# Queries and keys projected with features on the partitions and regrouped by head with on-chip DMAs

### What is the reference?

```python
nq   = rms(x @ w_cq, g_qnorm);  ckv = rms(x @ w_ckv, g_kvnorm)      # 96 and 32 features
q    = [nq @ w_dq_nope, rope(nq @ w_dq_rope)]                        # per head 32 + 64
k1   = [ckv @ w_dk_nope, rope(x @ w_krope) / 16, same for all heads]
kw   = [.., rope(..)] of x @ w_wink;  v1 = ckv @ w_dv;  vw = x @ w_winv
ks, vs = keys and values of the 32 tokens with the highest x @ w_imp
a1 = attn(q, k1, v1, causal);  a2 = attn(q, ks, vs);  a3 = attn(q, kw, vw, causal)
out = (g0 * a1 + g1 * a2 + g2 * a3) @ w_proj                         # g: softmax gate per sequence
```

### Which lines change?

Queries and window keys are projected with features on the partitions for four heads at once: a bank holds the first halves of the rotated features of four heads (32 partitions each) in 256 columns, and the second halves in the other 256. The rotation is two products over 128 partitions and 512 columns on VectorE and one sum on GpSimd, which lands in a staging tile. The parts that are not turned go to the same tile by two ScalarE copies. VectorE casts the staging tile to bf16 beside the exact values, and DMAs regroup it by head into `kt`; the shared rotated keys come by a DMA that repeats them. The values of all 16 heads are projected 512 columns at once, one of four pieces in each step. The sequences are taken in pairs, with two sets of latents. Weight preparation is regrouped in nine equal pieces.

```diff
+        rc = {x: sb(f"rc_{x}", [P, 2, T]) for x in "qk"}
+        rs = {x: sb(f"rs_{x}", [P, 2, T]) for x in "qk"}
+        stage = [sb(f"stage{i}", [P, 3, 3, KC]) for i in range(2)]
+        kt = [sb(f"kt{i}", [P, HG, 3, KC]) for i in range(2)]
...
+                def load_shared_keys(b, par):
+                    sp.dma_start(kt[par][0:ROPE, :, K1, :], kr_d[b].unsqueeze(1).to_broadcast([ROPE, HG, KC])).then_inc(kr_in[par], 16)
...
+                def move(par, i, j, which):
+                    sp.dma_start(kt[par][j * HALF:(j + 1) * HALF, i, which, :], stage[par][i * HALF:(i + 1) * HALF, j, which, :]).then_inc(kt_in[par], 16)
+                def move_turned(at):
+                    sp.wait_ge(s["turned_cast"], step(at) + 1)
+                    for j in (UA, UB):
+                        for i in range(HG):
+                            move(at.g % 2, i, j, slice(Q, KW + 1))
+                def move_plain(at):
+                    sp.wait_ge(s["plain_cast"], step(at) + 1)
+                    for i in range(HG):
+                        move(at.g % 2, i, UN, slice(K1, KW + 1))
+                def body(at):
...
+                    if ahead(at):
+                        sp.wait_ge(s["s2_ps"], step(at) + 1)
+                        if g >= 2:
+                            load_shared_keys(seq(at) + 1, g % 2)
+                        load_sel_keys(m)
+                        move_turned(m)
+                        move_plain(m)
+                        sp.wait_ge(s["vbd_ready"], step(at) + 1)
+                        load_sel_values(m)
...
+                def unit(dst, weights, x):
+                    for n, (i, j) in enumerate([(0, 0), (0, 1), (1, 0)]):
+                        last = nc.tensor.matmul(dst, weights[:, i], x[:, j, :], start=(n == 0), stop=(n == 2))
+                    return last
+                def q_unit(at):
...
+                    unit(bank(at, 0)[:, 0:T], w["nt"][:, :, at.g, UA, :], nt[at.par])
+                    unit(bank(at, 0)[:, T:2 * T], w["nt"][:, :, at.g, UB, :], nt[at.par]).then_inc(s["q_ps"], 1)
...
+                def values(dst, par, piece):
+                    which, t = divmod(piece, NT)
+                    x = (nt, xt)[which][par]
                     for n, (i, j) in enumerate([(0, 0), (1, 0), (0, 1)]):
+                        last = nc.tensor.matmul(dst, x[:, j, t * P:(t + 1) * P], w["v"][which][:, i, :], start=(n == 0), stop=(n == 2))
+                    last.then_inc(s["v_ps"], 1)
...
                 def rough(at, u):
+                    k1b, qb, kwb = (rounded(kt[par][0:D, :, n, T:KC]) for n in (K1, Q, KW))
                     if u == 0:
+                        pe.wait_ge(kt_in[par], (same(at) + 1) * (16 * MOVES))
+                        pe.wait_ge(kr_in[par], (seq(at) + 1) * 16)
...
TensorE's step after the change (n: next group, m: the one after it):
+                    scores(at, 0, range(2))
+                    if ahead(at):
+                        q_unit(m)
+                    scores(at, 1, range(2))
+                    if ahead(at):
+                        k_unit(m)
...
+                    if prep(at):
+                        rough(n, 0)
+                    scores(at, 2, range(2))
+                    if prep(at):
+                        rough(n, 1)
+                    if ahead(at):
+                        plain_unit(m)
+                    if prep(at):
+                        rough(n, 2)
+                    scores(at, 3, range(2))
+                    if prep(at):
+                        rough(n, 3)
+                    if ahead(at):
+                        plain_kw_unit(m)
+                    selected_scores(at)
+                    if prep(at):
+                        rough(n, 4)
+                    if not last(at):
+                        value_unit(at)
+                    weigh(at, 0, False)
...
VectorE:
+                def rotate(at, x, u, ready, done, added):
...
+                    src = pj[:, (at.g + u) % 2, :].rearrange("p (j c) -> p j c", j=2)
+                    nc.vector.tensor_tensor(rc[x][:, :, :], src, cos_t, ALU.mult).then_inc(s[done], 1)
+                    nc.vector.tensor_tensor(rs[x][:, :, :], src[:, ::-1, :], sin_t, ALU.mult).then_inc(s[done], 1)
+                def cast_turned(at):
+                    part = stage[at.g % 2][:, UA:UN, Q:KW + 1, :]
...
+                    nc.vector.tensor_copy(rounded(part[:, :, :, T:KC]), part[:, :, :, 0:T]).then_inc(s["turned_cast"], 1)
...
VectorE's step:
+                    if ahead(at):
+                        rotate_q(m)
+                    if not starts(at):
+                        normalise2(before)
+                    if ahead(at):
+                        rotate_k(m)
...
+                    if prep(at):
+                        selected_cast(n)
+                        maxima(n, 0)
+                        maxima(n, 1)
+                    if not starts(at):
+                        normalise13(before)
+                    if prep(at):
+                        maxima(n, 2)
+                    if ahead(at):
+                        cast_turned(m)
+                    if prep(at):
+                        maxima(n, 3)
+                    if ahead(at):
+                        cast_plain(m)
+                    if prep(at):
+                        for part in (4, 5, 6):
+                            maxima(n, part)
...
GpSimd's step: the sums of the rotation stand between the masks (before, after them)
+                    mask(at, 0)
+                    if ahead(at):
+                        add_q(m)
+                    mask(at, 1)
+                    if ahead(at):
+                        add_k(m)
+                    mask(at, 2)
+                    blocks(at)
+                    mask(at, 3)
+                    if not starts(at):
+                        branches(before)
```

More of the change, by code:

```diff
@@ L22 @@
+from collections import namedtuple
 from contextlib import ExitStack
@@ L46 @@
 QR = HG * ROPE
[L47 removed]
+UC = HG * HALF
+KC = T + T // 2
 E1 = 9
@@ L61 @@
 NEG = -1e30
+UA, UB, UN, UK = 0, 1, 2, 3
+W_NT = 0
+W_V1 = W_NT + G * 4 * UC
+W_XT = W_V1 + H * VH
+W_VW = W_XT + G * 3 * UC
+NWALL = W_VW + H * VH
+WCH = 512
 BR1, BR3, BR2 = 0, 1, 2
@@ L184, in mixture @@
         kr = sb("kr", [P, BT, ROPE])
-        krt = [sb(f"krt{i}", [ROPE, BTOK]) for i in range(2)]
+        krt = [sb(f"krt{i}", [ROPE, SPB, KC]) for i in range(2)]
         rmx = sb("rmx", [P, BT])
@@ L887, in stages, with seq, step @@
[L887 to L896, removed]
+        At = namedtuple("At", "half par g")
+        def seq(at):
+            return at.half * 2 + at.par
+        def step(at):
+            return seq(at) * G + at.g
@@ new lines, in same, with nxt, first, last @@
+        def same(at):
+            return seq(at) * 2 + at.g // 2
+        def nxt(at, d=1):
+            g = at.g + d
+            if 0 <= g < G:
+                return At(at.half, at.par, g)
+            if g < 0:
+                return At(at.half, 0, g + G) if at.par else At(at.half - 1, 1, g + G)
+            return At(at.half + 1, 0, g - G) if at.par else At(at.half, 1, g - G)
+        def first(at):
+            return isinstance(at.half, int) and at.half == 0 and at.par == 0
+        def last(at):
+            return isinstance(at.half, int) and at.half == B // 2 - 1 and at.par == 1
@@ new lines, in prep, with ahead, starts, rounded @@
+        def prep(at):
+            return not (last(at) and at.g >= G - 1)
+        def ahead(at):
+            return not (last(at) and at.g >= G - 2)
+        def starts(at):
+            return first(at) and at.g == 0
+        def rounded(x):
+            return x.bitcast(BF16)
+        spread = {"start": (0, 1), "first turned": (2,), "first plain": (3, 4), "second turned": (5, 6, 7), "second plain": (8, 9),
+                  "values": (10, 11), "rough": (12,), "rough 3": (13,), "rough 5": (14, 15)}
@@ L897, in attend, with both @@
         assert [u for us in spread.values() for u in us] == list(range(NS * G))
+        ZERO, ONE = At(0, 0, 0), At(0, 0, 1)
+        END = At(B // 2 - 1, 1, G - 1)
         def loop(eng, body):
[L901 to L904, removed]
+            def both(half):
+                for par in range(2):
+                    for g in range(G):
+                        body(At(half, par, g))
+            both(0)
+            with eng.Fori(1, B // 2 - 1) as half:
+                both(half)
+            both(B // 2 - 1)
@@ L959, in store_selected @@
                                  skt[:, u % RING].rearrange("p q i c -> p q (i c)")).then_inc(sk_out[u % RING], 16)
-                load_latents(0)
-                load_plain_latents(0)
-                load_seq(0)
+                load_seq(0, 0)
+                load_seq(1, 1)
+                for par in range(2):
+                    load_shared_keys(0, par)
                 store_selected(0)
@@ L967, in _ @@
                 sp.wait_ge(sk_out[0], 16)
-                load_sel(0, 0)
```

(226 more changed lines are left out.)

653 lines of the change are left out of this document (227 added, 426 removed).

### What did one profiled run look like?

The page is one execution under the profiler, slowest core; times in us unless marked ns, Lnnn a source line. Parts: engine busy times, 40 slices in busy tenths (PEclk is TensorE's granted clock), DMA queues, the critical chain, the costliest instruction groups (busy, mean ns, idle before and its releaser), DMA issues.

```text
span 1579.6 us, 42212 instructions
## 1 busy us (share of the span) xinstructions
PE 1499.8 (95%) x13034; PEld 1190.4 (75%) x13034; DVE 1259.8 (80%) x4401; ACT 921.5 (58%) x2313; POOL 603.1 (38%) x1000
## 2 busy tenths in 40 slices
PE   4999999999789999999999999999999999999997
PEld 3888888888467777777777777777777777777775
DVE  5675657666778898888888898888888898888883
ACT  4444434443556666666656666666656666666664
POOL 4100000002444455444545454444544454444543
PEclk8999999999999999999999999999999999999999
DMA  5401111010310101010100101010000101010000
GB/s 172 97 25 44 43 44 40 28 38 7 106 41 20 26 12 33 3 32 6 30 17 18 29 6 33 3 32 8 28 17 18 32 5 32 3 32 10 27 11 5
DMA packets 78637, 47.92 MB, mean 30 GB/s; under 512 B 26096, under 2 KB 71664, under 8 KB 78576
## 3 DMA queue, kind: packets, MB, share of 16 engines
q1 hardware_dynamic: 78576, 47.20, 10.8%
HBM read 29.34 MB, written 17.83 MB: 30 GB/s over the span
## 4 chain that ended last, share of the span: by engine, by line
PE 42%; DVE 16%; ACT 11%; issue 5%; POOL 0%; DMA 0%; ACTq 0%; DVEq 0%; POOLq 0%
PE pj L984 7%; PE dn L1134 6%; PE av L1134 6%; ACT qt L1306 5%; DVE qt L1426 5%; DVE kw L1431 5%; PE sc L1107 5%; PE mx L1057 3%; DVE kwb L1421 3%; PE sc L1115 2%; PE sc L1108 2%; PE mx L1150 2%; PE mx L1062 2%; DVE qb L1421 2%; PE mx L1058 2%
## 5 line engine op out<-in xcount | busy, mean ns | idle before, releaser
L1626 POOL TENSOR_SCALAR_AFFINE_SELECT prob<-prob 128x256 f32<-128x256 f32 x512 | 229.6, 472 | 436.2 <-ACT prob L1311 436.2
L1464 DVE CUSTOM_DVE_ANT_0 junk<-mx,const 128x128 bf16<-128x128 f32 (+1 forms) x1024 | 303.4, 353 | 28.6 <-PE mx L1058 27.8
L1311 ACT ACTIVATE prob<-sc 128x384 f32<-128x384 f32 x512 | 235.3, 485 | 106.0 <-PE sc L1108 102.6
L715 PE MATMUL ph<-xhl,w 128*128 128x512 f32 x864 | 225.3, 410 | 8.9 <-DVE hid L545 8.6
L1306 ACT COPY qt<-mx 32x256 f32<-32x256 f32 x256 | 92.8, 363 | 196.7 <-PE mx L1093 191.9
L400 ACT ACTIVATE silu<-ph 128x512 f32<-128x512 f32 x144 | 85.2, 597 | 199.5 <-PE ph L715 199.4
L715 PEld LDWEIGHTS ph<-xhl,w 128*128 128x128 f32 x864 | 161.1, 193 | 47.0 <-DVE hid L545 11.8
L1107 PE MATMUL sc<-qt,k 128*128 128x256 f32 x512 | 164.6, 403 | 16.1 <-ACT prob L1311 14.5
L545 DVE TENSOR_TENSOR hid<-ph,silu 128x512 f32<-128x512 f32 x144 | 97.0, 689 | 85.6 <-ACT silu L400 84.3
L1618 POOL TENSOR_TENSOR tok_k<-rcos_k,rsin_k 128x256 f32<-128x256 f32 x128 | 118.3, 945 | 115.2 <-DVE rsin_k L1407 115.2
L1107 PE MATMUL sc<-qt,kw 128*128 128x256 f32 x512 | 156.7, 388 | 0.0
(11 more groups left out here) (189 smaller groups left out, 3407.1 us busy)
## 6 DMA issues: line engine op xcount, KB each, us to landing
xt_d<-xhl SPq DMA_DIRECT2D x16, 256.0 KB, 2.5
nt_d<-nhl SPq DMA_DIRECT2D x16, 256.0 KB, 2.5
a_nt<-nt_d SPq DMA_DIRECT2D x16, 256.0 KB, 2.7
a_nk<-nt_d SPq DMA_DIRECT2D x16, 256.0 KB, 2.6
a_xt<-xt_d SPq DMA_DIRECT2D x16, 256.0 KB, 2.7
vc<-vs_d SPq DMA_DIRECT2D x256, 4.0 KB, 1.5
ks_d<-s_kt SPq DMA_DIRECT2D x16, 192.0 KB, 2.4
ks<-ks_d SPq DMA_DIRECT2D x64, 48.0 KB, 1.8
```

Source lines behind the costliest of these rows:

```text
L715: last = nc.tensor.matmul(ph[:, 2 * c + j, :], w[wi], x[xi], start=(n == 0), stop=(n == 2))
L1311: nc.scalar.activation(prob[g % 2][:, i, j, :], sc[:, j, 0:TQ], ACT.Exp, scale=SCALE).then_inc(s["exp_done"], 1)
L1464: nc.vector.tensor_tensor_reduce(out=junk[:, n, 0:width], in0=bank[:, at:at + width], in1=cst("mask")[:, T - width:T], scale=1.0, scalar=- ...
L1626: ins = nc.gpsimd.affine_select(out=at[j], in_=at[j], compare_op=ALU.is_ge, fill=0.0, base=0, pattern=[[0, 2], [1, P]], channel_multiplier=-1)
```

### How fast was the old version?

| what | value |
|---|---|
| time, median of 3 runs | 1,584.0 us (1,582.87 to 1,585.48) |
| profiled execution's span | 1,579.6 us |
| TensorE busy | 1,499.8 us (95%) |
| VectorE busy | 1,259.8 us (80%) |
| ScalarE busy | 921.5 us (58%) |
| GpSimd busy | 603.1 us (38%) |
| in 1,000 to 1,500 us: TensorE, VectorE, ScalarE, GpSimd busy | 487.6, 434.9, 325.9, 246.8 us |
| granted TensorE clock in that stretch | 1.00 |
| same matmul (line 984, second query tile) of two steps | starts at 998.79 and 1,016.23 us: 17.4 us a step |
| `a_nt` load, 256 KB | 2.7 us from issue to landing |

### What happened to the run time?

Change in run time: +5.1%.

The changed kernel takes 1,666.7 us (median of 4 runs, 1,651.0 to 1,674.2) against 1,584.5 us for the kernel before (now the median of 4): a ratio of 1.051, 95% interval 1.046 to 1.056. It is slower.

What follows compares the result with a forecast made beforehand. TensorE was taken to bound the kernel where the change acts; its net saving plus shorter waits, 1 to 2 us a step, taken as 1.5 us times 63 steps, gave 94 us: 1,490 us, range 1,430 to 1,570 us.

Steps and rivals of the forecast that it cites:

- the relief of VectorE and ScalarE: Attention steps: work taken from both engines gives back little more than TensorE's named waits, 0.45 us a step.
- The saving on TensorE: Attention steps: 4.7 us of transposes and projections go, 3.2 to 4.2 us of matmuls come; net 0.5 to 1.5 us.
- The step on the DMAs: Twelve on-chip DMAs a step, 5.2 us of issues, land 8 to 9 us after the turned cast, hidden behind 11 us.
- The path to the slower side: Issues and transfers take 4 us longer, rough scores wait about 3 us a step, near 1,630 us; slower: chance 0.16.

### Why was the prediction wrong?

The main cause: in every step TensorE stands still before the first rough scores of the next group, for 1.0 to 2.7 us, 1.66 us in the mean, and its clock falls after many of these waits. Two things end the wait close together: VectorE's cast of the selected keys, which the change placed behind the two rotations, and the last of the twelve DMAs that regroup queries and keys by head. With the cast put ahead of the rotations and the rough scores put behind one more head's exact scores, nothing left out, the same kernel took 1,536.6 us instead of 1,666.7: these two places in the order are worth 130 us, more than the whole loss of 82 us.

- That TensorE bounds the kernel, and that the relief of VectorE and ScalarE is worth little by itself, was right as far as the runs show. VectorE went from 1,259.8 to 972.6 us busy, and the 46 us that the reordered kernel gained are no more than TensorE's own saving.
- The saving on TensorE, 0.5 to 1.5 us a step, had the right size (by its own prices the new matmuls come to 4.3 us at most, not 4.2); taking 1.5 us, waits included, for the sum was too much. From start to start the projections take 21 / 6 x 0.80 + 0.87 = 3.7 us of a step where 4.7 us went, a gain of 1.0 us. Over 64 steps this is 64 us. A new wait of about 3 us at each turn of the loop (16.0 us in 5 turns, below) takes some back, and the reordered kernel ended 46 us below the kernel before (1,582.7 us, measured beside it).
- The step on the DMAs failed. The prediction took 0.43 us an issue, let the last transfer land 8 to 9 us after VectorE's cast of the rotated parts, and held it hidden behind 11 us of TensorE work. The 0.43 us came from a small load; the twelve regrouping issues took 8.9 us in the step shown (8.2 in the median of all), 0.74 us each with the pauses between them, and began 0.9 us after the cast, behind another load. The last one lands at about 1,036.3 us, 11.8 us after the cast ended (1,024.52), while TensorE's work reaches the need after 10.6 us (at 1,035.1), close to the 11 forecast. With the cast of the selected keys put first, leaving four of the twelve out was worth 74 us (1,607.6 to 1,533.9).
- The wait for the cast of the selected keys was put at nothing. The prediction asked what VectorE's work costs, not where its results are awaited. TensorE projects the window keys, VectorE turns them (0.69 and 0.68 us) and only then casts the selected keys, which TensorE wants next. The cast needs none of this; put first and nothing else changed, the kernel took 1,607.6 us, 59 us less. With the cast left where it was and four DMAs left out, the wait stayed at 1.6 us a step (1,640.7 us).
- The path to the slower side named the DMAs alone, 4 us late. That was nearly the size of their lateness, but its sum does not come out: 4 us on 8 to 9 pass the 11 us by 1 to 2, not 3, and 3 us in 63 steps on top of 1,490 give about 1,680, not 1,630. A wait that has two causes does not yield to one cure: the early cast alone gave 59 us, four DMAs left out alone 26, both together 133.
- The prediction has no term for the clock. It was 0.96 over the attention steps instead of 1.00, since in 22 of the 64 steps TensorE ran on after the wait at the lower of its two levels, 1.2 instead of 2.4 GHz. With idle matmuls put into the wait the clock was 0.99, and the kernel took 1,640.6 us, 26 us less.

### What carries over to other kernels?

When an engine's work is moved or reordered, ask for each of its results who waits for it and what stands ahead of it in the engine's order: a 0.3 us cast that needed nothing from TensorE came 1.5 us after TensorE was ready for it, because it stood behind work that waited for TensorE itself. Price a chain of DMAs by the issues in a row on its queue, with the duration of an issue of the same shape, and leave slack at the point of need. When a part of a wait stays after the cause that the profile names is gone, look for the second event that ends close to it, and take both away in one run.

### What did the runs show of the hardware?

- TensorE's granted clock fell after some waits of 1.7 to 2.4 us and not after others as long: after one of 1.79 us it was 0.63 over the next 4.6 us, after one of 1.81 us (at 1,000.49 us) and after the longest, 2.68 us, it was 1.00. What decides between them stays open. The Trainium skill, in "TensorE: Matmul & The Clock Gate", section "HAM oscillation — how this bites in real kernels", describes the fall for longer waits on DMAs: the matmuls after the wait start at the lower clock. The trace agrees, with shorter waits, and with idle matmuls in the wait the clock was low in 1 of 64 steps instead of 22.
- The issue of a 256 KB load of 128 partitions took 0.36 us on the SP queue, that of a regrouping transfer of 32 partitions and 96 or 144 KB 0.59 us in the median, and a chain of twelve 7.5 to 9.0 us over the 64 steps, pauses included, 8.2 us in the median.
- At the turn of the loop, whose body now holds eight steps instead of four, TensorE waited 2.8 to 3.5 us for nothing that the profile shows ("issue", 15.6 us in 5 times), and did so in every variant (2.7 to 3.5 us, and 4.1 to 4.2 us where ScalarE issued a part of the DMAs). The waits of the kernel before list none in its steps, and the instruction queue moved 1.75 MB instead of 0.44. That the longer body is the cause was not tried.
